# Cross-attention and a mixture of experts on one core: sixteen expert blocks fixed from the first 24 tiles, and their slots worked between the steps of the last tiles

### What does this kernel compute?

```python
# x, ctx: (8, 512, 256) float32; 16 heads of 16; 8 experts of 256 x 256
def reference(x, ctx, Wq, bq, Wk, bk, Wv, bv, gamma, beta, gate_w, expert_w):
    d = layernorm(x)
    q, k, v = heads(d @ Wq.T + bq), heads(ctx @ Wk.T + bk), heads(ctx @ Wv.T + bv)
    z = merge(softmax(q @ k.T) @ v)                       # no 1/sqrt(d)
    x = x + (layernorm(z + d) * gamma + beta)
    t = layernorm(x)
    chosen = argmax(t @ gate_w.T, axis=-1)                # one of 8 experts per token
    return x + t + t @ expert_w[chosen].T                 # out: (8, 512, 256)
```

### Which lines change?

The counts after 24 tiles (`ET`) fix 16 slots (`ES`): full blocks of 128 rows that those tiles alone fill, taken expert by expert. `early_tables` writes their bases and experts in period 30; their loads start in the last periods, and the eight pairs of early slots (`EQ`) stand in each engine's list from the end of the last period on: pairs 0 and 1 are worked through before tile 31's place is settled, pair 2's rows are readied there, and pairs 2 to 7 are completed behind the tables. The final tables (`count_blocks`, `place_slots`) are made for the other 24 slots, of the rows that are left. The fourth tile group's scatters (tiles 20 to 23) all go in period 30. The slot product is a plain float32 matmul of the float32 rows and experts: the high and low copies of the rows, VectorE's `low_xfT`, and GpSimd's cuts of the experts are gone. The ring of results has 10 places instead of 6, and VectorE completes pair q - 3 behind the statistics of pair q instead of q - 4.

```diff
-    XR, RR, RP = 6, 6, 12
+    XR, RR, RP = 6, 10, 12
     PQ = NS // 2
+    EB = B - 3
+    ET = (EB + 1) * TT
+    ES = ET - E
+    EQ, FS = ES // 2, NS - ES
+    EG = TT * EB + 9
...
-        experts_hi = sb("experts_hi", [P, KC, NE], F32R)
-        experts_lo = nc.alloc_sbuf_tensor_at("experts_lo", [P, KC, NE], F32R, offset=v_offset)
+        ctx_parts = sb("ctx_parts", [P, 4 * KC * S], F32R)
...
-        XFT_BANKS = (0, 1)
-        MIX_BANKS = (2, 3, 4)
+        XFT_BANKS = (4, 5)
+        MIX_BANKS = (2, 3, ZT_BANK)
...
+            sp.wait_ge(early_done, 2)
             sp.wait_ge(pads_in, LOADS)
             for j in range(2):
+                sp.wait_ge(scattered[j], LOADS * ET // 2)
+            for G, first, end in ((GALL - 3, 0, 7), (GALL - 2, 7, 11), (GALL - 1, 11, ES)):
+                sp.wait_ge(st_ready, st_at["st", G, HG - 1, TT - 1] + 1)
+                for i in range(first, end):
+                    load_row(i)
+            sp.wait_ge(tab_done, 2)
+            for j in range(2):
                 sp.wait_ge(scattered[j], LOADS * NT // 2)
-            for i in range(NS):
+            for i in range(ES, NS):
...
-            def cut_expert(e):
+            def add_identity(e):
...
-                pool.wait_ge(experts_added, KC * (e + 1))
-                cols = slice(e * D, (e + 1) * D)
-                nc.gpsimd.tensor_copy(experts_hi[:, :, cols], experts[:, :, cols]).then_inc(experts_high, 1)
-                pool.wait_ge(experts_high, e + 1)
-                nc.gpsimd.tensor_tensor(experts_lo[:, :, cols], experts[:, :, cols], experts_hi[:, :, cols].bitcast(F32),
-                                        ALU.subtract).then_inc(experts_low, 1)
...
-                if G >= 10 and G % 4 in (2, 3) and G < GALL - 1:
+                    add_identity(G - NT // 2 - 2)
+                if G >= 10 and G % 4 in (2, 3) and G < EG + 1:
                     scatter((G - 10) // 4, range(2 * (G % 4 - 2), 2 * (G % 4 - 2) + 2))
+                if G == EG + 1:
+                    scatter(EB, range(TT))
...
-            scatter(B - 2, range(TT))
-            scatter(B - 1, range(TT))
...
-            for q in range(PQ):
+            scatter(B - 2, range(TT))
+            store_rows(0)
+            scatter(B - 1, range(TT))
+            for q in range(1, PQ):
...
-            def high_xfT(q):
+            def copy_xfT(q):
                 i = q % 2
                 act.wait_ge(xfT_ready, q + 1)
                 if q >= 2:
                     act.wait_ge(mixed, q - 1)
-                nc.scalar.activation(xfT_hi3[:, i].rearrange("p j c s -> p (j c s)"), ps[:, XFT_BANKS[i], :], ACT.Copy).then_inc(xfT_high, 1)
...
+                nc.scalar.activation(xfT[:, i].rearrange("p j c s -> p (j c s)"), ps[:, XFT_BANKS[i], :], ACT.Copy).then_inc(xfT_copied, 1)
...
+            tail_std(NT - 2)
+            for q in range(3):
                 take_std(q)
-                normalize(q)
-            high_xfT(0)
-            take_std(2)
-            for q in range(PQ):
+            take_zT(GALL - 1)
+            take_entry(NT - 3)
+            normalize(0)
+            take_entry(NT - 2)
+            copy_xfT(0)
+            tail_std(NT - 1)
+            normalize(1)
+            take_entry(NT - 1)
+            copy_xfT(1)
+            take_entry(NT)
+            normalize(2)
+            take_entry(NT + 1)
+            take_std(3)
+            for q in range(2, PQ):
+                copy_xfT(q)
+                if q == EQ - 1:
+                    take_std(q + 1)
+                    normalize(q + 1)
+                    take_std(q + 2)
+                    continue
                 if q + 1 < PQ:
-                    high_xfT(q + 1)
-                if q + 2 < PQ:
-                    normalize(q + 2)
-                if q + 3 < PQ:
-                    take_std(q + 3)
+                    normalize(q + 1)
+                if q + 2 < PQ and q != EQ - 2:
+                    take_std(q + 2)
...
+            def early_tables():
+                dve.wait_ge(steps_set, 2)
+                dve.wait_ge(count_done, EB + 1)
+                dve.wait_ge(v_aug_done, TT * (B - 1))
+                nc.vector.tensor_tensor(early_counts, count[:, (EB + 1) % 2, :], starts[:, :], ALU.subtract).then_inc(early, 1)
+                nc.vector.memset(taken_ends[:, 0:1], 0.0).then_inc(early, 1)
...
+                nc.vector.tensor_tensor(early_over, across(early_counts, ET), along(steps[:, 1:ET + 1], E), ALU.is_ge).then_inc(early, 1)
+                dve.wait_ge(early, 4)
+                nc.vector.reduce_sum(full, early_over, AX_X).then_inc(early, 1)
+                dve.wait_ge(early, 5)
...
+                nc.vector.tensor_scalar(expert_tab[:, 0:ES], early_sum3, float(D), None, ALU.mult).then_inc(early_done, 1)
+                nc.vector.scalar_tensor_tensor(early_base, early_sum1, float(P), steps[:, 0:ES], ALU.add, ALU.add).then_inc(early, 1)
+                nc.vector.tensor_copy(base_tab[:, 0:ES], early_base).then_inc(early_done, 1)
...
+                if G == EG + 1:
+                    early_tables()
...
-            def low_xfT(q):
-                i = q % 2
-                dve.wait_ge(xfT_high, q + 1)
-                if q >= 2:
-                    dve.wait_ge(mixed, q - 1)
-                nc.vector.tensor_tensor(xfT_lo3[:, i].rearrange("p j c s -> p (j c s)"), ps[:, XFT_BANKS[i], :],
-                                        xfT_hi3[:, i].rearrange("p j c s -> p (j c s)").bitcast(F32), ALU.subtract).then_inc(xfT_low, 1)
+                nc.vector.scalar_tensor_tensor(rs4[:, i, 1, :], mv4[:, i, :, 0], -1.0, rs4[:, i, 0, :], ALU.mult, ALU.mult).then_inc(row_scale, 1)
...
+            def row_moments(q):
                 row_bn(q)
                 row_aggr(q)
+
+            def complete(q):
+                row_targets(q)
+                finish(q)
+
+            row_moments(0)
+            row_moments(1)
+            for step in range(3):
+                token_major(GALL - 2, step)
+            last_z(GALL - 2)
+            for step in range(5):
+                choose(B - 2, step)
+            row_moments(2)
+            last_row(NT - 2)
+            row_scales(0)
+            for step in range(3):
+                token_major(GALL - 1, step)
+            last_z(GALL - 1)
+            row_scales(1)
+            for step in range(3):
+                settle(B - 2, step)
+            last_row(NT - 1)
+            complete(0)
+            row_scales(2)
+            for step in range(5):
+                choose(B - 1, step)
+            complete(1)
+            for step in range(3):
+                settle(B - 1, step)
+            row_moments(3)
+            count_blocks()
+            row_scales(3)
+            place_slots()
+            complete(2)
+            row_moments(4)
+            row_scales(4)
+            for q in range(5, EQ):
+                row_moments(q)
+                complete(q - 2)
                 row_scales(q)
-            row_bn(2)
-            row_aggr(2)
-            row_scales(2)
-            low_xfT(0)
-            for q in range(PQ):
-                if q + 1 < PQ:
-                    low_xfT(q + 1)
-                if q + 3 < PQ:
-                    row_bn(q + 3)
-                    row_aggr(q + 3)
-                if q >= 1:
-                    row_targets(q - 1)
-                    finish(q - 1)
-                if q + 3 < PQ:
-                    row_scales(q + 3)
-            row_targets(PQ - 1)
-            finish(PQ - 1)
+            for q in range(EQ, EQ + 2):
+                complete(q - 2)
+                row_moments(q)
+                row_scales(q)
+            row_moments(EQ + 2)
+            row_scales(EQ + 2)
+            for q in range(EQ + 3, PQ):
+                row_moments(q)
+                complete(q - 3)
+                row_scales(q)
+            for q in range(PQ - 3, PQ):
+                complete(q)
...
                 starts_at = [pe.value_load(expert_tab[0:1, 2 * q + j:2 * q + j + 1], min_val=0, max_val=(E - 1) * D) for j in range(2)]
-                pe.wait_ge(xfT_high, q + 1)
-                pe.wait_ge(xfT_low, q + 1)
+                pe.wait_ge(xfT_copied, q + 1)
                 if q >= 3:
                     pe.wait_ge(result_done, q - 2)
+                elif q == 2:
+                    pe.wait_ge(zT_done, GALL)
                 for j in range(2):
                     cols = bass.ds(starts_at[j], D)
-                    passes = [(l[:, i, j, c, :], r[:, c, cols]) for c in range(KC)
-                              for l, r in ((xfT_hi3, experts_hi), (xfT_lo3, experts_hi), (xfT_hi3, experts_lo))]
+                    passes = [(xfT[:, i, j, c, :], experts[:, c, cols]) for c in range(KC)]
                     ins = thirds(ps[:, MIX_BANKS[q % 3], j * D:(j + 1) * D], passes)
...
-            pe.wait_ge(tab_done, 2)
-            pe.wait_ge(experts_low, E)
+            gate_entry(NT - 3)
+            gate_entry(NT - 2)
+            pe.wait_ge(max_done, 2 * HG * GALL)
```

(210 more changed lines are left out.)

6 lines of the change are left out of this document (1 added, 5 removed).

### What did one profiled run look like?

How to read it: one execution, slowest core, us unless ns; L and a number is a source line. 1 busy time by engine, 2 the same in 40 slices (tenths; PEclk the granted TensorE clock), 3 DMA queues, 4 the chain that set the end, 5 groups by cost and what they waited for, 6 DMA issues and landing times.

```text
span 579.1 us, 10815 instructions
## 1 busy us (share of the span) xinstructions
PE 509.5 (88%) x3052; PEld 277.7 (48%) x3052; DVE 482.8 (83%) x865; ACT 416.3 (72%) x881; POOL 291.3 (50%) x489
## 2 busy tenths in 40 slices
PE   3899998999999999999999999999999983177770
PEld 2888885534334444444444444444444332066660
DVE  5888977968999999999999999999999446478870
ACT  5456563457898898988898988988898972266640
POOL 9123112300444545654654887797653784127673
PEclk9799998558999999999999999999999997579995
DMA  8589993622363233433433443443331101335530
GB/s 272 200 313 339 338 279 132 185 67 68 86 158 99 78 95 84 120 80 91 124 90 105 117 130 113 132 122 99 102 107 44 51 11 55 91 107 173 170 121 28
DMA packets 64505, 74.94 MB, mean 129 GB/s; under 512 B 22079, under 2 KB 39871, under 8 KB 64449
## 3 DMA queue, kind: packets, MB, share of 16 engines
q1 hardware_dynamic: 60992, 65.86, 38.6%
q0 software_dynamic: 3456, 8.41, 3.9%
HBM read 46.95 MB, written 28.33 MB: 130 GB/s over the span
## 4 chain that ended last, share of the span: by engine, by line
PE 71%; DVE 7%; issue 7%; DMA 6%; SPq 5%; ACT 3%; POOL 2%; ACTq 0%; POOLq 0%; DVEq 0%
PE ps L1448 21%; PE ps L1324 18%; PE ps L1434 14%; PE ps L1303 9%; DMA k_free<-sorted_scr 2%; PE ps L1355 2%; PE ps L1464 2%; PE ps L1460 2%; DVE row_max L947 2%; SPq L460 2%; PE ps L1372 1%; SPq L476 1%; PE ps L1360 1%; DMA work<-in_x 1%; ACT xfT_hi L893 1%
## 5 line engine op out<-in xcount | busy, mean ns | idle before, releaser
L947 DVE TENSOR_REDUCE row_max<-ps 128x2 f32<-128x1024 f32 x256 | 305.0, 1206 | 25.8 <-PE ps L1324 22.8
L827 ACT ACTIVATE work<-ps 128x512 f32<-128x512 f32 x512 | 274.0, 602 | 40.7 <-PE ps L1434 37.1
L1434 PE MATMUL ps<-q_op,k_op 50*128 50x512 f32 x512 | 208.3, 469 | 3.8 <-ACT work L827 1.9
L1324 PE MATMUL ps<-k_op,q_op 48*128 48x512 f32 x512 | 181.8, 465 | 4.4 <-DVE row_max L947 4.1
L1324 PEld LDWEIGHTS ps<-k_op,q_op 48*128 48x128 f32 x512 | 80.8, 196 | 130.1 <-DVE row_max L947 96.0
L1448 PE MATMUL ps<-work,v_aug 128*32 128x512 f32 x1024 | 138.2, 614 | 0.8
L1434 PEld LDWEIGHTS ps<-q_op,k_op 50*128 50x128 f32 x512 | 93.6, 191 | 44.8 <-ACT work L827 27.8
L723 POOL DMA_INDIRECT out<-q_free,work x40 | 39.4, 985 | 36.7 <-DVE q_free L1272 25.9
L588 POOL TENSOR_TENSOR shift_parts<-maxT,shift_parts 128x32 fp32r<-128x32 f32 x32 | 8.1, 253 | 97.5 <-ACT shift_parts L758 97.2
L678 POOL DMA_INDIRECT sorted_scr<-rows,work x32 | 32.9, 1030 | 14.7 <-DVE work L1101 7.2
L584 POOL TENSOR_TENSOR experts_hi<-work,experts_hi 128x1024 fp32r<-128x1024 f32 x7 | 16.7, 2383 | 46.3 <-ACT experts_hi L764 46.2
(11 more groups left out here) (162 smaller groups left out, 825.4 us busy)
## 6 DMA issues: line engine op xcount, KB each, us to landing
op_scr<-parts SPq DMA_DIRECT2D x32, 512.0 KB, 3.9
q_op<-op_scr SPq DMA_DIRECT2D x64, 128.0 KB, 2.6
k_op<-op_scr SPq DMA_DIRECT2D x64, 128.0 KB, 2.7
k_free<-sorted_scr SPq DMA_DIRECT2D x40, 128.5 KB, 2.4
work<-in_ctxT SPq DMA_DIRECT2D x8, 512.0 KB, 5.7
work<-in_x SPq DMA_DIRECT2D x8, 512.0 KB, 6.2
q_op<-op_scr SPq DMA_DIRECT2D x64, 64.0 KB, 2.5
k_op<-op_scr SPq DMA_DIRECT2D x64, 64.0 KB, 2.7
```

The costliest lines, as they stand in the source:

```text
L827: nc.scalar.activation(probs[slot], st_bank("st", G, h, kt), ACT.Exp).then_inc(exp_done, 1)
L947: nc.vector.reduce_max(row_max[:, i, at:at + 2], mx_bank(G, unit), AX_X).then_inc(max_done, 1)
L1324: ins = nc.tensor.matmul(mx_bank(G, unit)[:, second, :], q_op[rows_of, pair, qt * P:(qt + 1) * P], k_op[rows_of, pair, :], start=True, sto ...
L1434: nc.tensor.matmul(bank, k_op[rows_of, pair, kt * P:(kt + 1) * P], q_op[rows_of, pair, :], start=True, stop=True).then_inc(st_ready, 1)
```

### How fast was the old version?

| quantity | value |
|---|---|
| median of 3 runs | 581.15 us (578.64 to 593.65) |
| the profiled execution | 580.9 us, span 579.1 us |
| PE busy in the span | 509.5 us (88%) |
| DVE (VectorE) busy | 482.8 us (83%) |
| ACT (ScalarE) busy | 416.3 us (72%) |
| POOL (GpSimd) busy | 291.3 us (50%) |
| from 490 to 500 us | PE 0.00, DVE 5.14, ACT 0.00, POOL 4.12 us busy, granted TensorE clock 0.50 |
| from 520 to 540 us | PE 14.90, DVE 16.95, ACT 13.11, POOL 13.41 us busy, clock 1.00 |

### Did it help?

New time over old: 1.022, so slower.

The changed kernel takes 592.43 us (589.33 to 595.19, four runs) against 580.37 us before (four runs with the one made beside it): a ratio of 1.022, with a 95% interval of 1.018 to 1.025. The ratio is of the fast executions alone; one of the four before (593.65 us) was a slow one. The forecast was 559 us; the change makes the kernel slower.

The account below looks back on a forecast made before the run. GpSimd's indirect stores were taken to bound the tail: last scatter at about 498 us, 38 stores (49 us) to 547 us, 3 us of gaps and 7.7 us of ending, span 558 us, time 559 us, range 550 to 570.

Parts of the forecast that it names:

- the last scatter at 498 us: End of GpSimd's scatters: pair work between the last tiles' steps delays it by 2 to 4 us, to about 498 us.
- 38 stores at 1.29 us: Tail behind the last scatter: GpSimd's indirect stores start 1.29 us apart, 49 us for 38, reaching 547 us.
- 7.7 us of ending: End of the kernel: the span ends 7.7 us behind GpSimd's last store, as in the kernel before.
- The rival that was named: Last tile: interleaved waits hold up VectorE and TensorE, scatter 20 us later, about 583 us; no chance of its own given.
- Two or three gaps of 3 us in all: Tail, ahead of pair 2's sum: GpSimd waits while VectorE makes the final tables, 3 us in all.
- a cover for the tables: Behind the last scatter: pairs 2 to 7 cover the final tables and remaining loads; GpSimd idled 20.72 us there before.
- The product, expected at about 1.68 us: TensorE, per pair: four float32 matmuls take about the twelve passes' 1.68 us; 0.69 us of VectorE goes; neither sets the pace.

### Why was the prediction wrong?

The prediction took GpSimd's indirect stores for the pace of the tail, let eight early pairs cover the final tables and the loads, and summed the last scatter at 498 us, 38 stores at 1.29 us, 3 us of gaps and 7.7 us of ending to a span of 558 us.

- **The last scatter at 498 us, 2 to 4 us later than before: right.** It ended at 496.47 us, 1.2 us later (495.25 us before), and pair 0's stores fell into the wait ahead of it. The rival that was named, the last tile's place held up by 20 us, did not occur; the time of 583 us given for it was nearer than the forecast, by another cause.
- **38 stores at 1.29 us, and 7.7 us behind the last: right as costs.** GpSimd's stores start 1.29 us apart where nothing holds them, and the span ended 7.6 us behind the last one (587.5 less 579.95 us).
- **Two or three gaps of 3 us in all: the step that failed.** Behind the last scatter GpSimd waited 37.84 us in eleven waits, 34.5 us more than the 0.30 us that otherwise passes between two of its stores. That is 31.5 us over what was allowed; the profiled execution (589.33 us) missed the forecast by 30 us, the median by 33. The gap ahead of pair 2, where the prediction placed it, was 3.7 us and near the 3 allowed. The others were not foreseen: 22.1 us ahead of pairs 3 to 6, 5.8 us ahead of pair 8 and 2.8 us behind that.
- **Why it failed.** The prediction called the early pairs (the first eight, made of rows placed early) a cover for the tables and took it that they would run at GpSimd's pace, since neither the product nor VectorE's work came up to it. It did not follow one pair through the order of the engines' lists. In the change VectorE makes the scales of pair q behind the sum of pair q - 2, and that sum waits for a product; TensorE transposes pair q behind that product and ahead of the product of pair q - 1. So each product waits for the transposes of the pair behind it, these for the scales, and the scales for the sum of the product just made: a loop with no overlap, 7.7 to 8.0 us per pair. The Trainium skill, "Perfetto Trace Analysis", "Tensor Engine Instruction (MATMUL, LD_WEIGHTS)", calls ScalarE, VectorE and GpSimd strict FIFO, and the trace agrees: the scales, 0.34 us of the chain, run directly behind the sum at each turn of the pairs 5 to 7, though the statistics that they need had been ready since before the product.

**The main cause, shown:** that order in VectorE's list, for the early pairs behind the tables. With the scales of pairs 4 to 7 put ahead of the sums, and nothing else changed but pair 4's statistics moved with them, the pairs came 3.4 to 3.9 us apart and the kernel took 573.13 us instead of 592.43, 1.2% below the kernel before instead of 2.2% above it; the last store was 17.9 us earlier, 17.8 of them won between pair 2's stores and pair 6's.

- **The product, expected at about 1.68 us: mis-sized, a small part of the loss.** Four float32 products take 1.99 us at the upper clock and 3.79 us at the lower, in the loop. The kernel before with this product alone took 578.54 us, 0.3% less than before, and the changed kernel with the three passes put back took 591.31 us, as long as the change. There the pairs still came 6.6 us apart, so the product had some 1.1 us of each 7.7; what that run won behind the last scatter (4.6 us) it lost ahead of it, where the scatter ended 6.3 us later.
- **The clock: a part of the loss, and a consequence.** The prediction did not count on a lower clock. In the loop TensorE waited 2.18 us between a product and the next transposes, the granted clock stood at 0.50 from 520 to 530 us, and the product took 3.79 us. The Trainium skill, "TensorE: Matmul & The Clock Gate", "What's actually happening", says that the clock is set by how busy TensorE has been recently; the runs agree, in that repeating each of these products in TensorE's waits brought it to 1.00 from 510 to 530 us. With that the loop still took 5.70 us per pair and the kernel 586.30 us: some 6 us of the 12 lost are won back so, but the order alone won 19.
- **What stays between 573 and 559 us.** In the reordered kernel GpSimd still waits 17.0 us more than its stores' spacing behind the last scatter: 3.7 us ahead of pair 2, whose sum stands behind the tables, 4.3 us ahead of pairs 3 to 6, 5.7 us ahead of pair 8, the first of the final tables, and 3.2 us after that. These 14 us more than the 3 allowed are about the rest of the miss. They were not tried one by one. For pair 8 the trace points at the order again and not at its loads: its statistics stand behind the sum of pair 6 in VectorE's list and start right behind it (516.41 us, the sum at 515.81 us).

### What carries over to other kernels?

That no engine has more work per turn than the pace doesn't make the pace: follow one item from its start to its end through every engine's list, and ask at each wait what stands behind it in that list. A short step that many wait for (here 0.34 us of scales) belongs ahead of a step that waits for a product, whenever its own inputs are ready. When a pipeline is cut into a front and a back part, look at how many items it keeps in flight in each: the loop before had the sum four pairs behind the statistics, the early part of this one two, with the scales behind it.

### What did the runs show of the hardware?

A product of four float32 matmuls (128 x 128 by 128 x 256) took 1.99 us, the twelve float32r passes that it replaced 1.68 us, at the same clock; no gain for TensorE, but it frees VectorE of 0.69 us per pair. The granted clock made a loss of order larger: the loop took 5.70 us per turn at 1.00 and 7.7 to 8.0 us with the clock mostly at 0.50. The waits that the loop itself makes brought it there: with repeated products in them the clock stood at 1.00.
